# Second attention: row swaps by DMA, division one turn later, value products for two key blocks at a time

### Which function is being tuned?

```python
def apply_rope(t):
    ...
    return t * cos + rotate_half(t) * sin      # rotate_half: (-x2, x1) of each pair of neighbours

qkv = h @ w_qkv.T
q, k = apply_rope(q), apply_rope(k)
k = concatenate([pm, k]); v = concatenate([pm, v])
scores = einsum('bhid,bhjd->bhij', q, k) * scale         # causal
attn = softmax(scores, axis=-1)
out = einsum('bhij,bhjd->bhid', attn, v)
return out.transpose(0, 2, 1, 3).reshape(b, n, heads * dim_head) @ w_out.T
```

### What was edited?

The stream shuffle goes. ScalarE copies each projection out of PSUM (`raw`), and two DMA transfers for each write its even rows to the odd rows of the other tile and the odd to the even. VectorE then multiplies by cosine and sine, both from SBUF, for queries and keys; GpSimd's sine product goes. Both sums (`roped`) come at step 13. Division and output projection of both halves belong to the pair `past`. Value products are issued at steps 2, 4, 6, 8, 10, 12 and 13, for two blocks at a time in most. The second turn of maxima is put in the middle of the value projection.

```diff
+    PV_AT = {2: (0,), 4: (1, 2), 6: (3, 4), 8: (5, 6), 10: (7, 8), 12: (9, 10), 13: (11,)}
-    SUMS_AT, NORM_AT, OUT_AT = 7, (9, 1), (11, 3)
+    SUMS_AT, NORM_AT, OUT_AT = 7, (0, 2), (1, 4)
-    SIN_AT, ROPE_AT = 6, (7, 13)
+    RAW_AT = {1: 0, 3: 1}
+    COS_AT, SIN_AT, ROPE_AT = {5: 0, 11: 1}, {12: 0, 10: 1}, 13
...
+            def swapped(n, t):                                   # SyncE
+                sp.wait_ge(raw_done, n * 2 + t + 1)
+                for a in range(2):
+                    sp.dma_start(sh[t][a::2, :], t1[t][1 - a::2, :]).then_inc(swap_done[t], 16)
...
-            def proj_v(n, p):                                    # TensorE
+            def proj_v(n, p, between):
                 s = sa_use()
                 for t in range(NI):
+                    if t == TC:
+                        between()
...
-                    if past is not None and m == OUT_AT[1]:
-                        proj_out(past, 1)
+                    if past is not None and m in OUT_AT:
+                        proj_out(past, OUT_AT.index(m))
-                    if before is not None and m == OUT_AT[0]:
-                        proj_out(before, 0)
-                    if before is not None and m >= 2:
-                        pv(before, 1 - p, m - 2, uses)
-                    if n is not None and m == TURN_AT[1]:
-                        max_turn(n, 1)
+                    if before is not None:
+                        for b in PV_AT.get(m, ()):
+                            pv(before, 1 - p, b, uses)
                 if ahead is not None:
-                    proj_v(ahead, 1 - p)
+                    proj_v(ahead, 1 - p, lambda: max_turn(n, 1))
...
+            def raw(n, t, use, r):                               # ScalarE
+                act.wait_ge(sa_full, use + 1)
+                wait_if(act, rope_done, (n - 1) * 2 + t + 1)
+                nc.scalar.activation(t1[t][:], sa[r][:], ACT.Copy).then_inc(raw_done, 1)
...
-            def rotate(n, t):                                    # VectorE
-                s, use = full()
-                nc.vector.tensor_tensor(t1[t][:], s[:], rope[:, 0, :], ALU.mult)
-                nc.vector.stream_shuffle(sh[t][:], s[:], swap).then_inc(sa_free, 1)
-                return use
+            def cosine(n, t):
+                dve.wait_ge(swap_done[t], n * 32 + 32)
+                nc.vector.tensor_tensor(t1[t][:], t1[t][:], rope[:, 0, :], ALU.mult).then_inc(cos_done, 1)
+
+            def sine(n, t):
+                dve.wait_ge(swap_done[t], n * 32 + 32)
+                nc.vector.tensor_tensor(sh[t][:], sh[t][:], rope[:, 1, :], ALU.mult).then_inc(sin_done[t], 1)
...
-                nc.gpsimd.tensor_tensor(sh[0][:], sh[0][:], rope[:, 1, :], ALU.mult).then_inc(sin_done, 1)
```

More of the change, by code:

```diff
@@ L835, in attention1 @@
     QK_AT = {1: 0, 2: 1}
+    PV_AT = {2: (0,), 4: (1, 2), 6: (3, 4), 8: (5, 6), 10: (7, 8), 12: (9, 10), 13: (11,)}
     TURN_AT, LAST_MAX_AT = (10, 13), 12
-    SUMS_AT, NORM_AT, OUT_AT = 7, (9, 1), (11, 3)
-    STACKS_AT = {0: [(0, 0)], 1: [(0, 1)], 2: [(1, 1), (0, 2)], 3: [(1, 0)], 4: [(1, 2)], 5: [(0, 3)], 6: [(1, 3)]}
+    SUMS_AT, NORM_AT, OUT_AT = 7, (0, 2), (1, 4)
+    STACKS_AT = {0: [(0, 0)], 1: [(0, 1)], 2: [(0, 2), (1, 1)], 3: [(1, 0)], 4: [(1, 2)], 5: [(0, 3)], 6: [(1, 3)]}
     STACK_NO = {piece: k + 1 for k, piece in enumerate(x for m in sorted(STACKS_AT) for x in STACKS_AT[m])}
-    SIN_AT, ROPE_AT = 6, (7, 13)
+    RAW_AT = {1: 0, 3: 1}
+    COS_AT, SIN_AT, ROPE_AT = {5: 0, 11: 1}, {12: 0, 10: 1}, 13
+    RECIP_AT = 0
     SA_USES = 2 * (1 + 2 + 2 * len(USES) + 2)
+    SAV_USES = SA_USES - 4
     ST_USES = 2 * (2 * NB + 2 + 2)
@@ L880, in attention1 @@
         sa_full, sa_free, st_full, st_free = sem("sa_full"), sem("sa_free"), sem("st_full"), sem("st_free")
-        sin_done, rope_done, stack_done, ql_done, kl_done = sem("sin_done"), sem("rope_done"), sem("stack_done"), sem("ql_done"), sem("kl_done")
+        rope_done, stack_done, ql_done, kl_done = sem("rope_done"), sem("stack_done"), sem("ql_done"), sem("kl_done")
         m_done, pv_done, add_done = sem("m_done"), sem("pv_done"), sem("add_done")
@@ L884, in attention1 @@
         vpm_done = sem("vpm_done")
-        sin_k_done = sem("sin_k_done")
+        raw_done, cos_done, sin_done = sem("raw_done"), sem("cos_done"), [sem("sin_done0"), sem("sin_done1")]
+        swap_done = [sem("swap_done0"), sem("swap_done1")]
         with nc.Block() as prep:
@@ L990, in body @@
                     return
+                if ahead is not None:
+                    for t in range(2):
+                        swapped(ahead, t)
                 for m in range(NB):
@@ L1005, in _ @@
                 load_w(p, p)
+            for t in range(2):
+                swapped(0, t)
             pairs(sp, body, (st,))
@@ L1009, in _, with sa_use @@
         def _(pe):
[L1010 to L1014, removed]
+            sar, sav, str_ = Ring(TURNS - 1, SA_USES), Ring(TURNS - 1, SAV_USES), Ring(TURNS - 1, ST_USES)
+            freed = [(sa_free, 0), (sa_free, 0)]
+            def sa_use(raw=None):
+                _, r = sar.next()
+                wait_if(pe, *freed[-2])
+                freed.append((sa_free, sav.next()[0] + 1) if raw is None else (raw_done, raw))
                 return sa[r]
@@ L1023, in proj_qk @@
                 pe.wait_ge(w_ready[p], n // 2 * 32 + 32)
-                s = sa_use()
+                s = sa_use(n * 2 + t + 1)
                 for c in range(2):
@@ L1129, in body @@
             def body(n, p, before, ahead):
+                if before is not None:
+                    freed[:] = [(sa_free, sav.count() - 1), (sa_free, sav.count())]
                 uses = {}
@@ L1140, in body @@
                         proj_qk(ahead, 1 - p, QK_AT[m])
-                    if past is not None and m == OUT_AT[1]:
-                        proj_out(past, 1)
+                    if past is not None and m in OUT_AT:
+                        proj_out(past, OUT_AT.index(m))
                     if before is not None and m == SUMS_AT:
                         sums(before, 0)
-                    if before is not None and m == OUT_AT[0]:
-                        proj_out(before, 0)
                     if n is not None and m == TURN_AT[0]:
                         max_turn(n, 0)
-                    if before is not None and m >= 2:
-                        pv(before, 1 - p, m - 2, uses)
-                    if n is not None and m == TURN_AT[1]:
-                        max_turn(n, 1)
+                    if before is not None:
+                        for b in PV_AT.get(m, ()):
+                            pv(before, 1 - p, b, uses)
                 if ahead is not None:
-                    proj_v(ahead, 1 - p)
+                    proj_v(ahead, 1 - p, lambda: max_turn(n, 1))
+                elif n is not None:
+                    max_turn(n, 1)
                 if before is not None:
@@ L1157, in body @@
                 if n is None:
-                    proj_out(before, 1)
+                    for c in range(2):
+                        proj_out(before, c)
             for t in range(2):
                 proj_qk(0, 0, t)
-            proj_v(0, 0)
-            pairs(pe, body, (sar, str_))
+            proj_v(0, 0, lambda: None)
+            pairs(pe, body, (sar, sav, str_))
         @block.scalar
         def _(act):
-            st = Ring(TURNS - 1, ST_USES)
+            st, sar = Ring(TURNS - 1, ST_USES), Ring(TURNS - 1, SA_USES)
             def stacks(n, p, h, part):
@@ L1186, in exps @@
                 if j == 0:
-                    wait_if(act, oT_done, n * 2 + c - 1)
                     out = esum[c][:, h, :]
@@ L1218, in reciprocals @@
                 nc.scalar.activation(rec[c][:], rec[c][:], ACT.Exp, scale=-1.0).then_inc(rec_done, 1)
+            def raw(n, t, use, r):
+                act.wait_ge(sa_full, use + 1)
+                wait_if(act, rope_done, (n - 1) * 2 + t + 1)
+                nc.scalar.activation(t1[t][:], sa[r][:], ACT.Copy).then_inc(raw_done, 1)
             act.preload_act_table_set("natural_log_exp_and_others")
             def body(n, p, before, ahead):
+                qk_uses = []
+                if ahead is not None:
+                    qk_uses.append(sar.next())
+                if second(before) is not None:
+                    sar.next()
+                if ahead is not None:
+                    qk_uses.append(sar.next())
+                for _ in range((2 * len(USES) if n is not None else 0) + (second(before) is not None) + (ahead is not None)):
+                    sar.next()
                 for m in range(NB):
@@ L1226, in body @@
                             use = exps(before, h, m)
-                    if m == 0 and second(before) is not None:
+                    if m == RECIP_AT and second(before) is not None:
                         reciprocals(1, use)
@@ L1231, in body @@
                         reciprocals(0, logarithms(before, 0))
```

(62 more changed lines are left out.)

### What does the profiler show before the change?

One profiled execution on the slowest core, in us unless ns is written; L12 is line 12 of the kernel. 1 busy time (PEld: TensorE's weight loads), 2 busy tenths in 40 slices (PEclk: granted clock), 3 DMA queues, 4 the chain that ended last, 5 costly groups with the idle time before them and its releaser, 6 DMA issues. The chain is left out here.

```text
span 2896.1 us, 46482 instructions
## 1 busy us (share of the span) xinstructions
PE 2567.1 (89%) x14656; PEld 1450.6 (50%) x14656; DVE 2144.4 (74%) x3564; ACT 1620.6 (56%) x2716; POOL 411.9 (14%) x544
## 2 busy tenths in 40 slices
PE   4788888888587489999999999999999969999998
PEld 2111111111554255555555555555555548888888
DVE  5999999998675689888988898888988732232232
ACT  2899999999232145555455545555555434445343
POOL 0000000000332222221122112221222000000000
PEclk7899999999898789999999999999999979999999
DMA  5411111100000100000000000000000010000000
GB/s 157 93 34 34 27 22 33 33 16 1 8 1 9 43 21 21 10 20 20 20 10 20 20 20 10 20 20 20 14 16 20 1 66 5 5 5 5 5 5 8
DMA packets 37991, 66.48 MB, mean 23 GB/s; under 512 B 4957, under 2 KB 22502, under 8 KB 37386
## 3 DMA queue, kind: packets, MB, share of 16 engines
q1 hardware_dynamic: 37898, 65.24, 8.0%
HBM read 37.70 MB, written 10.49 MB: 17 GB/s over the span
## 5 line engine op out<-in xcount | busy, mean ns | idle before, releaser
L357 DVE TENSOR_REDUCE s_neg_max<-s_scores 128x1 f32<-128x1024 f32 x512 | 597.6, 1214 | 35.5 <-PE s_scores L298 28.6
L382 ACT ACTIVATE s_exps<-s_scores,s_neg_max 128x1024 f32<-128x1024 f32 x512 | 568.4, 1112 | 58.7 <-DVE s_neg_max L357 54.7
L1199 ACT ACTIVATE s_exps<-s_scoresT 128x512 f32<-128x512 f32 (+3 forms) x640 | 279.2, 466 | 264.5 <-PE s_scoresT L1081 132.9
L1287 DVE TENSOR_REDUCE s_max<-s_scores 128x1 f32<-128x132 f32 (+7 forms) x512 | 369.6, 751 | 43.9 <-PE s_scores L1051 39.5
L298 PE MATMUL s_scores<-s_q_stack,s_k_stack 96*128 96x512 bf16 x1024 | 314.0, 393 | 86.2 <-ACT s_exps L382 49.6
L1327 DVE TENSOR_TENSOR s_exp_sum<-s_exp_sum,s_exps 128x1024 f32<-128x1024 f32 (+4 forms) x384 | 343.4, 894 | 14.8 <-PE s_outT L1103 7.7
L1077 PE MATMUL s_scoresT<-s_q,s_kHH 128*128 128x512 f32 (+3 forms) x768 | 330.3, 430 | 2.3 <-ACT s_exps L1199 1.3
L1580 ACT ACTIVATE s_hT<-s_ps_h,s_b 128x512 f32<-128x512 f32 x288 | 192.9, 688 | 230.3 <-PE s_ps_h L1513 229.6
L1667 DVE SCALAR_TENSOR_TENSOR s_acc<-s_ps_o,s_gates,s_acc 128x128 f32<-128x128 f32 x256 | 72.1, 344 | 305.9 <-PE s_ps_o L1526 305.9
L312 PE MATMUL s_post_acc<-s_exps,s_v_scaled 128*32 128x512 f32 x2048 | 276.0, 612 | 22.5 <-ACT post L372 21.8
L298 PEld LDWEIGHTS s_scores<-s_q_stack,s_k_stack 96*128 96x128 bf16 x1024 | 60.7, 98 | 428.0 <-ACT s_exps L382 378.2
(11 more groups left out here) (196 smaller groups left out, 3836.4 us busy)
## 6 DMA issues: line engine op xcount, KB each, us to landing
s_h_batch<-hT SPq DMA_DIRECT2D x32, 512.0 KB, 3.3
s_q_stack<-q_parts SPq DMA_DIRECT2D x48, 192.0 KB
s_k_stack<-k_parts SPq DMA_DIRECT2D x48, 192.0 KB
s_w<-qkv_wT SPq DMA_DIRECT2D x32, 192.0 KB, 2.4
k_parts<-s_qk_parts SPq DMA_DIRECT2D x40, 128.0 KB, 2.4
q_parts<-s_qk_parts SPq DMA_DIRECT2D x24, 128.0 KB, 2.4
s_w<-w1T SPq DMA_DIRECT2D x1, 2304.0 KB, 9.0
s_w<-w2T SPq DMA_DIRECT2D x1, 2304.0 KB
```

Of the source, the lines that this page charges most:

```text
L357: nc.vector.tensor_reduce(nm[:, u % RING, h:h + 1], ps[n % RING][:], AX, ALU.max, negate=True).then_inc(max_ready, 1)
L382: nc.scalar.activation(e[:, u % RING, h, :], ps[n % RING][:], ACT.Exp, bias=nm[:, u % RING, h:h + 1], accum_out=den[:, u % RING, h:h + 1]) ...
L1199: nc.scalar.activation(out[:, 0:n_q], stp[r][:, 0:n_q], ACT.Exp, scale=SCALE).then_inc(st_free, 1)
L1287: last = nc.vector.tensor_reduce(dst, src, AX, ALU.max)
```

### How long did it take before?

| what | before |
|---|---|
| timed runs, median | 2903.02 us |
| profiled execution: its time, its span | 2898.47 us, 2896.1 us |
| busy over the span: TensorE, VectorE, ScalarE, GpSimd | 89%, 74%, 56%, 14% |
| one body of the second attention: from one `sums` (L1118) at 1406.83 us to the next at 1447.94 us | 41.11 us |
| window of 1541 to 1582 us, one body: busy TensorE, VectorE, ScalarE, GpSimd | 39.90, 36.17, 21.76, 8.43 us |
| ScalarE copy of 64x1024 in a stack (L1179), mean | 1051 to 1053 ns |
| VectorE product with the cosine, product with the sine, sum of the two (L1257, L1263, L1273), mean | 1219, 1226, 1225 ns |
| GpSimd product with the sine for the queries (L1389), mean | 2913 ns |
| DMA share in the stage | 0.05 |

### What did the forecast say?

TensorE was taken to bound the second attention; 1.1 us of waits and 0.7 of grouping, less 0.5 of new waits, gave 1.3 us a body, some 37 us in all: 2864 us, between 2835 and 2888 8 times in 10.

### Faster or slower?

New time over old: 1.0112, so slower.

The kernel after takes 2932.98 us (2930.7 to 2934.88, 5 runs) where before takes 2902.85 (5 runs): a ratio of 1.0112, interval 1.01 to 1.0123, so 1.1% slower. The profiled execution took 2930.7 us, its span is 2928.8 us.

What follows compares the result with a forecast made beforehand.

Steps and rivals of the forecast that it cites:

- The bound: Second attention: TensorE sets the pace, busy 194.2 of 200 us at full clock, against VectorE's 175.9.
- the sum's term for new waits: Second attention: new waits from VectorE's crowded end of body and faster scores, taken as 0.5 us a body.
- the wait for the last maxima: TensorE's 0.73 us a body before turning the maxima should go, with half a value projection now in front.
- the crowding of VectorE's last steps: Sine product at step 12 and both sums at step 13 crowd VectorE's end of body; within the 0.5 us.
- the earlier turn: Turn of the maxima inside the value projection: should remove TensorE's 0.73 us wait in each body.
- scores would come nearly as fast as VectorE reduces them: Steps 3 to 12 of a body: a likely source of new waits, within the 0.5 us.
- its forecast of 0.7 us a body: Grouped value products: f32 groups fall from 12 to 8 a body, sparing TensorE 0.17 us for each group.
- Wait for the shuffle: TensorE's 0.41 us a body for the shuffle to free a score tile before the output projection should go.
- Copies and transfers: ScalarE gains two copies of 1.1 us each, staying far from full; 1 MB a body on queues 5% busy.
- the strongest way to a slower kernel: Copies or swaps hold up VectorE or the exponentials by 2.5 us a body, giving about 2930 us; slower 0.06.
- Ends of the stage: Second attention: a longer first rotation and last division cost about 5 us in all.
- The forecast's own sum: Net 1.3 us a body, 42 us over 32 bodies, less about 5 us: some 37 us gained.

### Why was the prediction wrong?

It forecast 1.3% less time, and 1.1% more was measured. The bound was right: TensorE sets the pace of the second attention, and only its work and its waits count. What failed is the sum's term for new waits, 0.5 us a body where 2.16 were measured, and with it the assumption that the wait for the last maxima goes. Point by point:

- **Main cause: the order on VectorE at the end of a body.** The forecast named the crowding of VectorE's last steps but gave all new waits together 0.5 us a body. The queries' sine product, 1.22 us, stands at step 12 in front of the last additions to the exponentials' sums, and TensorE waits 1.15 us for those in every body. Moving that product one step back, behind the additions, and nothing else, took the kernel from 2932.98 (1.0112 of before) to 2892.69 us (0.9989 of before), a body from 42.17 to 41.15 us, and the idle time ahead of the sums from 1.15 to 0.14 us. Giving it to GpSimd did the same (2897.55 us). The product shows nearly whole because of another part of the change: in the kernel before, the last additions ended 0.84 us ahead of TensorE's need, behind a whole value projection of 2.05 us, and the turn of the maxima in its middle left half of that (1.05 us) to hide them. The forecast counted the earlier turn as a gain and did not ask what else the value projection was hiding. That the two act together is read from the timelines; no run has put the turn alone back.
- **Second cause: grouping the value products costs more than it saves.** The forecast said that scores would come nearly as fast as VectorE reduces them, but kept that within the same 0.5 us. The saving was somewhat below its forecast of 0.7 us a body: TensorE's own work fell by 0.54 with the whole change, and undoing the grouping alone puts the grouping's part at 0.46. The value products at odd steps had been filling the time in which VectorE reduces a score tile. With one ring of two tiles and three uses of it in step 4, the output projection there now waits 1.01 us. With one product at every step again and the rest as in the change, that wait is 0.25, the one for the last maxima 0.35 instead of 0.62, the body 41.60 and the kernel 2907.79 us. Net, grouping costs 0.57 us a body.
- **Wait for the last maxima: forecast to vanish, went from 0.73 to 0.62 us.** Half a value projection was put ahead of the turn, 1.05 us of work, and still most of the wait stayed. Grouping accounts for 0.27 us of it, by the run with single products. That the sine and cosine products at steps 10 and 11 of VectorE, 1.22 us each ahead of the last maxima, account for the rest is argued from their place and not shown by a run.
- **Wait for the shuffle: gone as forecast**, but the same output projection waits longer for something else, as above.
- **Copies and transfers: right.** ScalarE's two copies (1.02 us each) and about 1 MB of swaps a body delay nothing that TensorE needs; the path named as the strongest way to a slower kernel, that they hold up VectorE or the exponentials, was not the one taken, though the time it gave, about 2930 us, is the one measured: that is chance. Only with the division put back where it was did TensorE wait for such a copy, 0.74 us a body. With the old rotation put back into the changed kernel it took 2984.31 us, so beside the other parts of the change they pay.
- **Later division: neutral beside the rest.** With the division put back where it was, the rest as changed, the kernel took 2935.61 us, 1.0128 of before where the change has 1.0112; the intervals overlap.
- **Ends of the stage: forecast to cost 5 us, gave back 4.3.** The first and the last body took 6.0 us less and what follows them 4.5 less, against 6.2 more ahead of them. How much of the 6.2 belongs to the first rotation isn't shown, as they include the stages ahead. The forecast's own sum gives 2903 less 37, 2866 us, where it says 2864.

Both costs undone together gave 2874.12 us, 0.9922 of before: 25 us below the kernel before (2899.38 us, timed beside it). That is not the forecast kernel, as it has no grouping, so its being near the 39 us forecast says nothing for the forecast's sum. That sum mis-sized the waits: 2.16 new us a body for 0.5, and 0.62 for the last maxima in place of none. With 0.16 less saved in work, that is 2.4 us a body, the whole way from the 1.3 us less that was forecast to the 1.1 us more that was measured.

The Trainium skill, in "TensorE: Matmul & The Clock Gate", section "Architectural detail: the array is 16× 32×32, not 1× 128×128", gives VectorE and ScalarE strictly ordered queues. The traces agree for VectorE: it ran the sine product ahead of the additions with TensorE idle for them, and one exchange in its program removed 1.01 us of waiting.

### What carries over to other kernels?

Where one engine paces a loop, write down for every step what it needs next from the others and check what stands ahead of just that in their programs; an engine that is 82% busy (163.9 of 200 us) can be late at one place and idle at another in the same body. A saving by grouping work on the pacing engine is worth only what remains after asking what that work was hiding. Work moved ahead of one wait is taken from behind it: ask what it was hiding there. And of a change with several parts, undo each alone: here the place of one product and the grouping cost, the transfers pay, the later division is neutral, and with both costs undone the kernel is better than before. The turn's place was not undone alone, and how the remaining gain divides stays open.

### What did the runs show of the hardware?

The granted clock of TensorE fell to half behind waits of about a microsecond. In one body of the kernel after, TensorE idled 0.62 and then 1.15 us, and behind that the granted clock fell (windows of 1 us; the granted clock is the third number from the end):

```profile
1716.00:1717.00 1.00, 1.00 (x4) 0.10 (x4) 1.00 (x1) 0.00 (x0) 0.00 (x0) 0.57 0.00 0
1717.00:1718.00 1.00, 1.00 (x3) 0.40 (x2) 1.00 (x2) 0.29 (x1) 0.00 (x0) 0.50 0.00 0
1718.00:1719.00 1.00, 1.00 (x4) 0.48 (x4) 1.00 (x2) 0.32 (x2) 0.00 (x0) 0.50 0.00 0
```

That is the step from 2.4 to 1.2 GHz. The same two waits stand in every body, but only 4 of the 29 bodies between the first and the last show the drop in the kernel after, and each of those took 43.55 us instead of 42.17: 1.4 us, 5.5 us in all, about a sixth of the loss. With waits of 1.31 and 1.98 us in a body (the old rotation in the changed kernel) all 29 show it; with 0.92, 1.04 and 0.74 (the old division) 9; with 1.15, 0.35 and 0.25 (one value product at every step) and with the sine product moved, none. What decides between bodies with the same waits, no run here shows. By the Trainium skill, "TensorE: Matmul & The Clock Gate", section "What's actually happening", the gate has just two levels, half and full rate; the rows of 0.50 and 1.00 agree.

GpSimd took 2.60 us for the sine product of 128x1024 in the run that gave it that product back, and 2.91 us in the kernel before; VectorE took 1.22 us, so the factor is 2.1 to 2.4. Off the path that cost nothing: the body took 41.16 us with the product on GpSimd and 41.15 with it last on VectorE. The Trainium skill, "GPSIMD Engine Reference", section "3.1 Elementwise — side-by-side cycle accounting", has a factor of 1.96 for an addition; the product here lies somewhat above it.
